# First attention in a three-phase kernel: scores made in two layouts, maximum subtracted on TensorE, sums from a column of ones

**Profile.** How to read it: one execution, slowest core, us unless ns; L and a number is a source line. 1 busy time by engine, 2 the same in 40 slices (tenths; PEclk the granted TensorE clock), 3 DMA queues, 4 the chain that set the end, 5 groups by cost and what they waited for, 6 DMA issues and landing times. The chain is left out here.

```text
span 784.6 us, 24255 instructions
## 1 busy us (share of the span) xinstructions
PE 639.8 (82%) x8444; PEld 533.8 (68%) x8474; DVE 614.2 (78%) x1918; ACT 509.2 (65%) x1130; POOL 483.5 (62%) x629
## 2 busy tenths in 40 slices
PE   0578976977878532899887999999999999999974
PEld 0457765766766411789766788888888888888863
DVE  6398999999999761586546778878887888788884
ACT  0589977878868200445424677787778777877774
POOL 2444456656657563344467877877787778776650
PEclk9999999999989755999989999999999999999996
DMA  5580001111110011455410000011001100110000
GB/s 158 151 299 24 22 29 32 42 35 35 38 32 20 23 40 34 117 144 141 132 38 20 22 26 23 22 30 29 23 23 29 29 23 23 28 30 16 13 8 17
DMA packets 52238, 39.66 MB, mean 51 GB/s; under 512 B 7192, under 2 KB 48792, under 8 KB 51736
## 3 DMA queue, kind: packets, MB, share of 16 engines
q1 hardware_dynamic: 35216, 24.07, 10.5%
q0 software_dynamic: 4096, 8.40, 3.7%
q10 hardware_dynamic: 12808, 5.65, 2.5%
HBM read 25.38 MB, written 12.71 MB: 49 GB/s over the span
## 5 line engine op out<-in xcount | busy, mean ns | idle before, releaser
L477 POOL TENSOR_TENSOR p_pr<-p_pr,p_rc 128x512 f32<-128x512 f32 x64 | 67.9, 1062 | 74.0 <-DVE p_rc L598 72.7
L432 ACT ACTIVATE p_qm<-ps_q,p_bqm,cst 128x128 f32<-128x128 f32 x256 | 92.9, 468 | 0.8
L484 POOL DMA_INDIRECT slots_in<-p_x,idx_all x64 | 64.1, 1001 | 31.8 <-DVE idx_all L584 16.9
L1131 PEld LDWEIGHTS p_w<-l_wo,p_oT 128*128 128x128 f32 x512 | 61.3, 195 | 26.4 <-issue 24.9
L1226 POOL DMA_INDIRECT p_gy<-slots_out,idx_all x64 | 66.7, 1042 | 19.9 <-issue 15.2
L1252 POOL TENSOR_TENSOR p_vd<-p_vd,l_bv 128x1024 f32<-128x1024 f32 x32 | 75.6, 2363 | 0.0
L1046 PE MATMUL p_r<-p_cT,l_wk 128*128 128x128 f32 x512 | 71.8, 285 | 2.5 <-PEq L734 2.5
L311 PE MATMUL ps_s<-p_kb,p_qm 128*128 128x128 f32 x512 | 72.3, 302 | 0.0
L1046 PEld LDWEIGHTS p_r<-p_cT,l_wk 128*128 128x128 f32 x512 | 65.6, 200 | 6.6 <-issue 3.4
L311 PEld LDWEIGHTS ps_s<-p_kb,p_qm 128*128 128x128 f32 x512 | 70.1, 220 | 0.0
L1131 PE MATMUL p_w<-l_wo,p_oT 128*128 128x128 f32 x512 | 65.7, 282 | 4.0 <-DVE p_y L1365 3.4
(11 more groups left out here) (203 smaller groups left out, 1817.7 us busy)
## 6 DMA issues: line engine op xcount, KB each, us to landing
p_xe<-slots_in SPq DMA_DIRECT2D x80, 64.0 KB, 2.1
slots_out<-p_ye ACTq DMA_DIRECT2D x80, 64.0 KB, 2.1
p_cT<-in_ctx_twice SPq DMA_DIRECT2D x32, 128.0 KB, 2.1
x_all<-in_x SPq DMA_DIRECT2D x8, 256.0 KB, 7.0
p_cT<-in_ctx_turned SPq DMA_DIRECT2D x32, 64.0 KB, 1.9
out_x<-p_y SPq DMA_DIRECT2D x32, 64.0 KB, 1.5
slots_in<-p_zeros SPq DMA_DIRECT2D x1, 1024.0 KB, 5.1
gu<-in_L_ffn_gate_w SPq DMA_DIRECT2D x1, 1024.0 KB, 6.6
```

Source lines behind the costliest of these rows:

```text
L432: last = act.activation(qm[p][:, :, j, :], ps_q[:, 0, :].rearrange("p (b s) -> p b s", b=2), ACT.Identity, bias=bqm[:, j:j + 1], scale=mas ...
L477: g.tensor_tensor(probs, probs, rc[p][:, 8 * b:8 * b + 8].unsqueeze(2).broadcast_to([P, 8, S]), ALU.mult).then_inc(pr_done, 1)
L484: g.indirect_dma_start(xbuf, bass.IndirectOffsetOnAxis(ap=idx_all[:, t, k:k + 1], axis=0), x2[:, t, :], None, bounds_check=ZERO - 1, oob_i ...
L1131: last = pe.matmul(ps_w[:, 0:D], oT[p][:, c, :, :], wo[:, c, :], start=(c == 0), stop=(c == HP - 1))
```

**Starting point.**

| stretch of the span | PE busy | DVE busy | ACT busy | POOL busy | granted clock of PE |
|---|---|---|---|---|---|
| 40 to 100 us | 50.25 | 56.15 | 55.08 | 25.20 | 0.97 |
| 200 to 280 us | 59.44 | 71.97 | 50.01 | 49.95 | 0.86 |
| 480 to 785 us (phase 3) | 284.69 | 243.32 | 224.47 | 214.88 | 0.97 |

**Computes.**

```python
x = x + _L0_xattn_ref(_layernorm(x, axis=-1), ctx_1024, ctx_1024, ...)   # 16 heads of 8
x = x + _L0_ffn_ref(_layernorm(x, axis=-1), ...)                         # 16 experts, top 2
x = x + _L1_xattn_ref(_layernorm(x, axis=-1), ctx_1024, ctx_1024, ...)   # 16 heads of 64
x = x + _L1_ffn_ref(_layernorm(x, axis=-1), ...)                         # quantised

# _L0_xattn_ref
q = _to_heads(query @ Wq + bq)
k = _to_heads(key @ Wk + bk)
v = _to_heads(value @ Wv + bv)
scores = jnp.einsum('bhqd,bhkd->bhqk', q, k) / jnp.sqrt(jnp.float32(D_HEAD))
attn = jax.nn.softmax(scores, axis=-1)
ctx = jnp.einsum('bhqk,bhkd->bhqd', attn, v)
return ctx.transpose(0, 2, 1, 3).reshape(B, S, D) @ Wo + bo
```

**Modification.** Scores are made once with queries on the partitions, in 64x64 quadrants, only for the maximum; and once turned, with keys on the partitions. The maximum is split into two bf16 parts (`mh`, `ml`), and products of these, spread over 64 columns, with minus the identity (`minus`) add the negative maximum to the turned scores in PSUM. ScalarE exponentiates straight from PSUM. V has a ninth column of ones for each head, so that the product with V also gives the sums; VectorE divides the 128 outputs, and one transpose turns them for the output projection. GpSimd masks half of the queries instead of ScalarE. The context is loaded once instead of doubled.

```diff
-        ps_s = ctx.enter_context(nc.psum_tensor("ps_s", [P, 2, 4, 2, S], F32))
-        ps_p = ctx.enter_context(nc.psum_tensor("ps_p", [P, 2, 4, P], F32))
+        ps_s = ctx.enter_context(nc.psum_tensor("ps_s", [P, 2, 2, 4, S], F32))
+        ps_t = ctx.enter_context(nc.psum_tensor("ps_t", [P, 2, 8, S], F32))
         ps_x = ctx.enter_context(nc.psum_tensor("ps_x", [P, 4, P], F32))
         ps_q = ctx.enter_context(nc.psum_tensor("ps_q", [P, 4, P], F32))
         ps_v = ctx.enter_context(nc.psum_tensor("ps_v", [P, 512], F32))
-        ps_o = ctx.enter_context(nc.psum_tensor("ps_o", [P, 4, P], F32))
+        ps_o = ctx.enter_context(nc.psum_tensor("ps_o", [P, 512], F32))
+        o_un, o_all = ps_o[:, 0:16 * (D0 + 1)].rearrange("p (h c) -> p h c", h=16), ps_o[:, 256:256 + P]
...
+                    pe.wait_ge(qp_done, t + 1)
+                    ge(pe, max_done, 2 * t)
+                    for n in range(8):
+                        b, j = n // 4, n % 4
+                        for r, x in ((0, 0), (1, 1), (0, 1), (1, 0)):
+                            ins = pe.matmul(ps_s[64 * x:64 * x + 64, r, b, j, :], qm[p][64 * r:64 * r + 64, b, 2 * j + x, :], kT[p][64 * r:64 * r + 64, b, :],
+                                            start=True, stop=True)
+                            if n == 7:
+                                ins.then_inc(s_mm, 1)
...
-                    p %= 2
-                    for b in range(2):
-                        pe.wait_ge(pr_done, 2 * t + 1 + b)
-                        ge(pe, pT_done, 2 * t - 1 + b)
-                        for j in range(4):
-                            last = pe.transpose(ps_p[:, b, j, :], pr[p][:, b, j, :, :], ident)
-                        last.then_inc(turned_p, 1)
...
-                    for b in range(2):
-                        pe.wait_ge(pT_done, 2 * t + 1 + b)
-                        for j in range(4):
-                            last = pe.matmul(ps_o[32 * j:32 * j + 32, b, :], vb[p][:, b, j, :, :], pT[p][:, b, j, :], start=True, stop=True)
-                    last.then_inc(o_mm, 1)
...
-                    for b in range(2):
-                        last = pe.matmul(ps_v[:, 128 * b:128 * b + 128], cT[p][:, b, :, :], wv[:, :], start=True, stop=True)
-                    last.then_inc(v_mm, 1)
+                    pe.matmul(ps_v[:, 0:D], cT[p][:, :], wv[:, :], start=True, stop=True).then_inc(v_mm, 1)
+                if ts.has(-1):
+                    t, p = ts.at(-1)
+                    p %= 2
+                    pe.wait_ge(vb_done, t + 1)
+                    pe.wait_ge(exp_done, 2 * t + 2)
+                    ge(pe, on_done, t)
+                    ge(pe, x1_done, t)
+                    for h in range(16):
+                        for b in range(2):
+                            rows = slice(64 * b, 64 * b + 64)
+                            ins = pe.matmul(o_un[rows, h, :], pT[p][rows, h // 8, h % 8, :], vb[p][rows, h, :], start=True, stop=True)
+                            if h == 15:
+                                ins.then_inc(o_mm, 1)
+                if ts.has(0):
+                    t, p = ts.at(0)
+                    p %= 2
+                    ge(pe, exp_done, 2 * t)
+                    for r, b in ((0, 0), (1, 1), (0, 1), (1, 0)):
+                        half = slice(64 * r, 64 * r + 64)
+                        pe.matmul(ps_t[64 * b:64 * b + 64, r, :, :], kT[p][half, b, :], qm[p][half, b, :, :], start=True, stop=False)
+                if ts.has(-1):
+                    t, p = ts.at(-1)
+                    pe.wait_ge(on_done, t + 1)
+                    pe.wait_ge(k_done, min(t + 3, NT))
+                    pe.wait_ge(qm_done, min(t + 3, NT))
+                    pe.transpose(ps_q[:, 2, :], on[p % 2][:, :, :].rearrange("p h c -> p (h c)"), ident).then_inc(turned_o, 1)
+                if ts.has(0):
+                    t, p = ts.at(0)
+                    p %= 2
+                    pe.wait_ge(mh_done, t + 1)
+                    pe.wait_ge(ml_done, t + 1)
+                    for r in range(2):
+                        for j in range(4):
+                            for m in (mh, ml):
+                                for b in range(2):
+                                    ins = pe.matmul(ps_t[64 * b:64 * b + 64, r, 2 * j:2 * j + 2, :], m[p][:, r, b, j:j + 1].broadcast_to([P, S]), minus[:, :],
+                                                    start=False, stop=(m is ml and j == 3))
+                                    if j == 3 and m is ml:
+                                        ins.then_inc(st_mm, 1)
                 if ts.has(-1):
                     t, p = ts.at(-1)
                     pe.wait_ge(oT_done, t + 1)
-                    pe.matmul(ps_o[:, 2, :], oT[p % 2][:, :, :], wo[:, :], start=True, stop=True).then_inc(ao_mm, 1)
-                if ts.has(3):
-                    t, p = ts.at(3)
+                    pe.matmul(o_all, oT[p % 2][:, :], wo[:, :], start=True, stop=True).then_inc(ao_mm, 1)
...
-                    ge(act, o_mm, t - 1)
-                    for r in range(2):
-                        act.wait_ge(turned_p, 2 * t + 1 + r)
-                        act.activation(pT[p % 2][:, r, :, :], ps_p[:, r, :, :], ACT.Copy).then_inc(pT_done, 1)
...
-                    p %= 2
-                    for r in range(2):
-                        act.wait_ge(sub_done, 2 * t + 1 + r)
-                        act.activation(pr[p][:, r, :, :, :], pr[p][:, r, :, :, :], ACT.Exp, scale=D0 ** -0.5).then_inc(exp_done, 1)
...
+                    act.activation(qT[p][:, :, :].rearrange("p b s -> p (b s)"), ps_q[:, 0, :], ACT.Identity, bias=bq[:, :]).then_inc(qT_done, 1)
+                    act.activation(kT[p][:, :, :].rearrange("p b s -> p (b s)"), ps_q[:, 1, :], ACT.Identity, bias=bk[:, :]).then_inc(k_done, 1)
+                    for j in range(HALF):
                         last = act.activation(qm[p][:, :, j, :], ps_q[:, 0, :].rearrange("p (b s) -> p b s", b=2), ACT.Identity,
                                               bias=bqm[:, j:j + 1], scale=mask[:, j:j + 1])
                     last.then_inc(qm_done, 1)
...
+                    act.wait_ge(turned_o, t + 1)
+                    ge(act, ao_mm, t - 1)
+                    act.activation(oT[p % 2][:, :], ps_q[:, 2, :], ACT.Copy).then_inc(oT_done, 1)
+                if ts.has(0):
+                    t, p = ts.at(0)
+                    p %= 2
+                    ge(act, o_mm, 2 * t - 2)
+                    for r in range(2):
+                        act.wait_ge(st_mm, 4 * t + 2 + 2 * r)
+                        act.activation(pT[p][:, r, :, :], ps_t[:, r, :, :], ACT.Exp, scale=D0 ** -0.5).then_inc(exp_done, 1)
...
+                    wide = [P, 2, 8 - HALF, S]
+                    g.tensor_tensor(qm[p][:, :, HALF:8, :], qT[p][:, :, :].unsqueeze(2).broadcast_to(wide),
+                                    mask[:, HALF:8].unsqueeze(1).unsqueeze(3).broadcast_to(wide), ALU.mult).then_inc(qp_done, 1)
...
-                    for b in range(2):
-                        g.wait_ge(rc_done, 2 * t + 1 + b)
-                        probs = pr[p][:, b, :, :, :].rearrange("p j r k -> p (j r) k")
-                        g.tensor_tensor(probs, probs, rc[p][:, 8 * b:8 * b + 8].unsqueeze(2).broadcast_to([P, 8, S]), ALU.mult).then_inc(pr_done, 1)
...
-                v.memset(vb[p][:, :, :, :, :], 0.0)
-                v.memset(kb[p][:, :, :, :], 0.0)
+                v.memset(vb[p][:, :, :], 1.0)
...
+            v.tensor_scalar(minus[:, :], ident, -1.0, None, ALU.mult).then_inc(setup, 1)
...
-                    ge(v, turned_p, 2 * t - 2)
+                    v.wait_ge(s_mm, 4 * t + 4)
+                    ge(v, ml_done, t)
                     for r in range(2):
-                        v.wait_ge(s_mm, 2 * t + 1 + r)
-                        m = mx[p][:, 8 * r:8 * r + 8]
-                        scores = ps_s[:, r, :, :, :].rearrange("p j h k -> p (j h) k")
-                        v.tensor_reduce(m, scores, AX.X, ALU.max).then_inc(max_done, 1)
-                        if r == 0:
-                            statistics(ts)
-                        v.wait_ge(max_done, 2 * t + 1 + r)
-                        v.tensor_tensor(pr[p][:, r, :, :, :].rearrange("p j h k -> p (j h) k"), scores, m.unsqueeze(2).broadcast_to([P, 8, S]),
-                                        ALU.subtract).then_inc(sub_done, 1)
-                sums(ts, 0)
-                if ts.has(-1):
-                    t, p = ts.at(-1)
-                    v.wait_ge(o_mm, t + 1)
-                    ge(v, ao_mm, t - 1)
-                    v.tensor_scalar(od[:, :, :], ps_o[:, 0:2, S:2 * S], odd, None, ALU.mult).then_inc(od_done, 1)
-                inverses(ts, 0)
+                        v.tensor_reduce(mx[:, r, :, :], ps_s[:, r, :, :, :], AX.X, ALU.max).then_inc(max_done, 1)
+                    statistics(ts)
+                    ge(v, st_mm, 4 * t - 4)
+                    v.wait_ge(max_done, 2 * t + 2)
```

(176 more changed lines are left out.)

31 lines of the change are left out of this document (10 added, 21 removed).

**Forecast.** TensorE was taken to bound the first attention: its products, projections, transposes and routing sum to 6.6 to 8 us a tile, with waits taken as 7.3 us, saving 11 us over 32 tiles; 771 us predicted, range 746 to 796.

**After the run.** The kernel now needs 5.8% more time.

The changed kernel takes 831.83 us (median of 4 runs, 829.79 to 833.2) against 782.7 us beside it: 5.8% slower, ratio 1.0576 with a 95% interval of 1.0536 to 1.0616. The span of the profiled execution grew from 784.6 to 829.1 us.

A forecast was written before the change was run, and what follows sets the result against it.

The forecast's parts named there:

- VectorE would no longer be the limit: First attention: VectorE falls from 7.7 to about 5 us a tile, ScalarE and GpSimd lose work, TensorE becomes the limit.
- the sum of TensorE's new products: First attention: score, turned-score, subtraction and value products plus some 2 us of other work, 6.6 to 8 us a tile.
- the quadrant scores: First attention: 32 small 64x64 score products a tile on TensorE, 1.2 us, from the third attention's rate.
- the value products: First attention: 32 value products of 9 columns on TensorE, 1.2 to 2 us, since only two quadrants alternate.
- the 32 subtractions: First attention: bf16 products subtracting the maximum on TensorE, 3.3 us if serial, 1.2 to 1.8 us in two column halves.
- The feared slower turn: Without quadrant overlap, subtraction and value products cost 2 us more: tile 8.5 us, kernel near 805 us; slower overall given 0.31.
- waits for the inverse and the ranks add a few tenths: First attention: waits for these add only a few tenths of a us to TensorE's 6.6 to 8 us a tile.
- one mean for unlike turns: First attention: 7.3 us against 7.7 us for every tile, taken as 0.35 us less on 32 tiles, 11 us.

**Why the prediction was wrong.**

**What the main cause was.** The change made TensorE the engine that sets the pace, and twice in every four turns TensorE stands still for VectorE's routing results, about 1.0 us for the logits and 2.0 us for the ranks; in ten of the twelve turns with such a wait it also ran in part at half clock. With the V projection moved to a PSUM bank where it need not wait for the routing, two waits to guard the new place, and nothing else of the design changed, the kernel went from 5.8% slower than before to 1.6% slower (799.53 us, ratio 1.0161 with an interval of 1.0093 to 1.0229).

**Right: VectorE would no longer be the limit.** It was forecast to fall to about 5 us a tile, with TensorE as the next limit. VectorE's busy share between 100 and 200 us fell from 98.2 to 50.1%, TensorE's rose from 78.4 to 90.1%.

**Right: the sum of TensorE's new products.** 7.3 us a tile was forecast, from the rates of the quadrant products and a bf16 product in phase 3. An ordinary turn, one without routing, took 7.50 us at the full clock. At that clock, from start to start in one turn, the quadrant scores took 1.1 us, the value products 1.8 us; the 32 subtractions took 0.9 us, below the 1.2 to 1.8 us forecast, so the column halves do overlap. The feared slower turn, in which they would not overlap, did not come. (It was put at 8.5 us, where the forecast's own terms, 7.3 and 2 us more, give 9.3.)

**Wrong: "waits for the inverse and the ranks add a few tenths".** This is the main step that failed: without that wait, 4.15 of the 5.76 points are gone. For the inverse it held, at 0.3 us a turn. But the turns with routing, two in four, took 11.34 and 11.03 us, 3.84 and 3.53 us over an ordinary one. The trace before already had the sign, in TensorE's lines between 100 and 200 us:

```profile
L375 PE MATMUL ps_v<-p_wv,p_cT 128*128 128x128 f32 x52 | 9.6, 314 | 14.0 <-DVE p_carry L561 12.0 <-DVE p_lg L525 2.0
```

There the V projection stood behind 14.0 us of idle TensorE, until VectorE had read the ranks (`p_carry`) and the logits (`p_lg`). It cost nothing, since VectorE was busy nearly all of the routing turns (8.87 of 8.98 and 8.50 of 8.68 us). When the pace passes to TensorE, each such wait becomes turn time.

**Wrong: one mean for unlike turns.** The prediction set 7.3 us against a mean of 7.7 us a tile. That mean was made of ordinary turns of 6.2 us and routing turns of 8.7 to 9.0 us. Set kind against kind, ordinary turns became 1.3 us slower, and only routing turns had anything to gain, exactly where the wait sits. Over all 31 turns the mean before was 7.34 us (227.57 us from the first maximum to the last), so even the forecast turn would have saved next to nothing. This is a second step that failed: with the wait gone the kernel is still 1.6% slower, not faster.

**Missing: the clock.** The prediction did not speak of it. The mean granted clock over phase 1 fell from 0.93 to 0.88. Before, TensorE also had half-clock stretches after its waits, but VectorE set the time, so they were free: of two rank turns one took 8.67 us at a mean clock of 0.80, the other 8.66 us at 0.65. Filling the wait with products that nobody reads, so that the wait stayed and only the idleness went, gave back 14 us (820.25 us, ratio 1.0401); taking the wait away gave 32 us (4.15% of 782.7). These are not the shares of the clock and of the standing still, because with the wait filled some 12 us of half clock came in other turns. Set turn by turn against full-clock turns of the same kind, the profiled execution of the changed kernel lost about 24 us to half clock and about 18 us to standing still. These two are estimates, which take 7.50 us for an ordinary turn, 8.63 for a logits turn with its wait, and 7.91 plus 1.97 for a rank turn.

For four turns in a row (two ordinary, logits, ranks), taken from stretches without half clock in the two kernels that test the wait, the account is: 30.12 us before; 30.56 without the wait, 0.4 more; 33.53 with the wait but fed, 3.0 more; 37.38 as changed, 3.9 more. Between the first maximum and the last lie six logits and six rank turns, so six such groups, 44 us; the span grew by 44.5 us. That the first maximum starts 6.4 us earlier brought nothing: the second turn took 12.39 us instead of 6.34, and no run shows why.

The Trainium skill, "TensorE: Matmul & The Clock Gate", Part 1, says that the slow clock is the default and activity lifts it; the filled wait agrees, with a granted clock of 1.00 in two routing turns where the changed kernel had 0.70 and 0.85. That is not all of it: with the V projection moved, one turn in which TensorE was busy from end to end still ran in part at half clock (0.81).

**What stays open.** Without the wait 1.6% remain. In its profiled execution, 9.3 us longer than that of before (span 793.9 against 784.6 us), five turns ran in part at half clock and took 6.9 us more than full-clock turns of their kind; the 0.4 us that a group of four turns is longer makes 2.6 us in six groups. Its runs point the same way: the fastest, 795.79 us, had a granted clock of 0.941, the slowest, 803.22 us, one of 0.926. Why the clock falls in some turns and not in others that do the same was not settled.

**What to carry to other kernels.**

Before work is moved from the engine that sets the pace to another, list that other engine's waits: idle time that is free today is charged in full once that engine sets the pace, and here the half clock that came with it was charged too. Compare turn by turn of the same kind, not by the mean of a stretch in which some turns do more than others. A result that a slow reader takes out of PSUM should not share its bank with a product that the next step needs at once.

**What the runs showed of the hardware that was not expected.**

Less work for TensorE did not make it faster: with 28 of 32 subtraction products a tile left out, ordinary turns fell to 6.93 us, but the mean clock of phase 1 fell from 0.88 to 0.82 and the time stayed (825 to 837 us, ratio 1.0593 against 1.0576).

The clock can fall without any idle time shown. In the kernel with the V projection moved, TensorE by stretch:

```profile
201.47:210.38 8.91, 8.91 (x191) 0.81 0.04 11
201.00:205.00 4.00, 4.00 (x109) 1.00 0.11 33
205.50:207.00 1.50, 1.50 (x13) 0.50 0.00 0
```

TensorE was busy all through that turn, and yet ran at half clock from about 205 us; just before, it had done the value products of 9 columns, as it does in turns that keep the full clock.

Those thin products are dear: 32 of them took 1.8 us at the full clock, 56 ns each, while 32 quadrant products of 64 columns took 1.1 us, 34 ns each. The Trainium skill, "TensorEngine Tiling (Array Packing)", section "Instruction Overhead", says that a product of one column takes as long as one of sixty; the trace agrees, with a mean of 212 ns for one record of 9 columns and 223 ns for one of 64. That the 9-column products start further apart, while they alternate between two quadrants instead of four, was not tested by itself.

VectorE's cast of 16 columns (`p_mh`) took 0.65 to 0.72 us in 18 of the 32 tiles of phase 1 and 0.17 to 0.23 us in the other 14. In all of the 18 and in none of the 14 GpSimd's mask product (`p_qm`, 1.03 us) was running beside it, and the cast ended within 0.03 us of that product's end. All six rank turns have the long cast. In the one shown it ran from 182.40 us, while the mask product ran from 182.06 to 183.09 us: about half a microsecond of the 1.97 us that TensorE waited, an estimate from 0.72 less 0.17 us.
